# Softmax sums in an attention kernel: the additions of two of four head pairs by accumulating DMA

**Profile.** How to read it: one execution, slowest core, us unless ns; L and a number is a source line. 1 busy time by engine, 2 the same in 40 slices (tenths; PEclk the granted TensorE clock), 3 DMA queues, 4 the chain that set the end, 5 groups by cost and what they waited for, 6 DMA issues and landing times.

```text
span 649.3 us, 7713 instructions; the slowest of 8 cores (645.6 to 649.3 us)
## 1 busy us (share of the span) xinstructions
PE 578.6 (89%) x2716; PEld 351.3 (54%) x2716; DVE 533.4 (82%) x690; ACT 278.4 (43%) x353; POOL 154.3 (24%) x105
## 2 busy tenths in 40 slices
PE   1869798799899999999999999999997979949993
PEld 0657444455456555565555555555452347838872
DVE  4887888699999999999999999988899895513334
ACT  3534343444444544445445454444444514313330
POOL 1743301122132222321223223000000134333421
PEclk9969899999999999999999999999998989979997
DMA  7701215100200210031020011001009900000001
GB/s 216 239 1 34 64 33 95 52 17 18 81 17 18 65 50 17 16 82 28 22 81 18 17 49 33 0 2 33 0 1 287 328 33 1 1 1 0 1 0 69
DMA packets 15964, 34.39 MB, mean 53 GB/s; under 512 B 1456, under 2 KB 1456, under 8 KB 15920
## 3 DMA queue, kind: packets, MB, share of 16 engines
q1 hardware_dynamic: 15920, 33.85, 17.9%
HBM read 32.79 MB, written 1.05 MB: 52 GB/s over the span
## 4 chain that ended last, share of the span: by engine, by line
PE 70%; DVE 13%; issue 8%; ACT 3%; POOL 2%; DMA 1%; SPq 0%; POOLq 0%; DVEq 0%; ACTq 0%
PE w_ps L993 23%; PE acc_ps L1019 16%; PE s_ps L1008 15%; PE acc_ps L1091 6%; DVE prob L699 3%; PE acc_ps L1101 2%; PE s_ps L1101 2%; PE w_ps L973 2%; DVE sums L716 2%; DMA rows<-in_ln_bias 1%; PE acc_ps L993 1%; DVE stats L625 1%; POOL w L464 1%; ACT prob L574 1%; ACT prob L570 1%
## 5 line engine op out<-in xcount | busy, mean ns | idle before, releaser
L570 ACT ACTIVATE prob<-s_ps,top 128x1024 f32<-128x1024 f32 x115 | 128.3, 1116 | 116.2 <-PE s_ps L1008 91.2
L699 DVE TENSOR_TENSOR prob<-prob,edge 128x1024 f32<-128x1024 f32 x128 | 162.6, 1270 | 16.5 <-ACT prob L570 13.8
L716 DVE TENSOR_TENSOR sums<-sums,prob 128x1024 f32<-128x1024 f32 x120 | 148.9, 1241 | 4.2
L1008 PE MATMUL s_ps<-q,kst 64*128 64x512 f32 x768 | 125.2, 431 | 9.5 <-ACT prob L574 5.9
L1019 PE MATMUL acc_ps<-prob,v 128*64 128x512 f32 x512 | 126.0, 613 | 0.0
L425 POOL TENSOR_TENSOR rstd<-var_e,minus_half 128x1 f32<-128x1 f32 x44 | 46.6, 1060 | 291.7 <-DVE var_e L632 291.7
L1008 PEld LDWEIGHTS s_ps<-q,kst 64*128 64x128 f32 x768 | 63.4, 187 | 86.9 <-issue 41.8
L993 PE MATMUL w_ps<-zt,wkv 128*128 128x512 f32 x372 | 95.3, 404 | 0.7 <-DVE q L678 0.5
L993 PE MATMUL w_ps<-wkv,zt 128*128 128x512 f32 x336 | 84.7, 401 | 0.0
L993 PEld LDWEIGHTS w_ps<-zt,wkv 128*128 128x128 f32 x372 | 68.1, 190 | 25.0 <-issue 9.2
L464 POOL TENSOR_TENSOR w<-w_raw,w 128x1024 fp32r<-128x1024 f32 x16 | 38.3, 2397 | 160.4 <-ACT w L594 153.2
(11 more groups left out here) (112 smaller groups left out, 515.8 us busy)
## 6 DMA issues: line engine op xcount, KB each, us to landing
z<-in_x SPq DMA_DIRECT2D x32, 256.0 KB, 2.7
adj<-in_adj_t SPq DMA_DIRECT2D x16, 512.0 KB, 3.9
w_raw<-in_w SPq DMA_DIRECT2D x4, 2048.0 KB, 22.2
v<-in_Wv SPq DMA_DIRECT2D x2, 512.0 KB, 9.8
ht<-in_h_target SPq DMA_DIRECT2D x4, 256.0 KB, 10.3
sums<-in_Wq SPq DMA_DIRECT2D x2, 512.0 KB, 12.3
sums<-in_Wk SPq DMA_DIRECT2D x2, 512.0 KB, 14.0
z<-in_Wo SPq DMA_DIRECT2D x1, 1024.0 KB, 7.4
```

Source lines behind the costliest of these rows:

```text
L570: act.activation(prob[:, u % PR], s_ps[:], ACT.Exp, bias=top[:, 2, m:m + 1], scale=QSCALE).then_inc(exp_ok, 2)
L699: dve.tensor_tensor(prob[:, u % PR], prob[:, u % PR], edge[:, p % 2, j].unsqueeze(1).broadcast_to([P, 2, T]), ALU.mult).then_inc(prob_ok, 1)
L716: dve.tensor_tensor(sums[:, m], first, prob[:, u % PR], ALU.add).then_inc(added, 1)
L1008: last = pe.matmul(s_ps[:, h], kst[rows, m, b, j * P:(j + 1) * P], q[rows, m], start=(i == 0), stop=(i == 2))
```

**Timings so far.**

- time, median of 3 runs: 650.92 us (650.42 to 656.17)
- time of the profiled execution: 651.15 us
- its span, slowest core: 649.3 us (cores: 645.6 to 649.3)
- TensorE (PE) busy: 578.6 us, 89%
- VectorE (DVE) busy: 533.4 us, 82%
- ScalarE (ACT) busy: 278.4 us, 43%
- GpSimd (POOL) busy: 154.3 us, 24%
- DMA packets' share of 16 engines: 17.9%
- chain that ended last: PE 70%, DVE 13%, issue 8%, ACT 3%

**Computes.**

```python
hs = layer_norm(h_source, ln1_scale, ln1_bias)      # x, 4096 x 512
ht = layer_norm(h_target, ln1_scale, ln1_bias)      # 4096 x 512
q = (ht @ Wq + bq).reshape(T, H, HD) / sqrt(HD)     # 8 heads of 64
k = (hs @ Wk + bk).reshape(S, H, HD)
v = (hs @ Wv + bv).reshape(S, H, HD)
logits = einsum('thd,shd->hts', q, k)
logits = where(edge_mask[None] != 0, logits, -1e30) # adjacency, 4096 x 4096
probs = softmax(logits, axis=-1)
ctx = einsum('hts,shd->thd', probs, v).reshape(T, D)
ht = layer_norm(ht + ctx @ Wo + bo, ln2_scale, ln2_bias)
out = _layernorm(x + ht + gelu(ht @ W1) @ W2)
```

**Change tried.** For pairs 0 and 2 the addition into `sums` is a DMA transfer from `prob` to `sums` with an add, both in SBUF, issued by GpSimd in its own order of work. The first of a pair is a plain copy. Each waits for the one before it. For pairs 1 and 3 VectorE adds as before. The semaphore `added` becomes two, one for each way.

```diff
+    DMA_ADDS = (0, 2)
+    add_at, so_far = {}, {"dma": 0, "dve": 0}
     for u, (p, m, j) in enumerate(units):
         if u >= pv_units:
-            adds += (p, j) != (FIRST, 0)
-            add_at[u] = adds
+            by = "dma" if m in DMA_ADDS else "dve"
+            so_far[by] += 16 if by == "dma" else (p, j) != (FIRST, 0)
+            add_at[u] = (by, so_far[by])
...
+        def add_by_dma(u):
+
+            p, m, j = units[u]
+            pool.wait_ge(prob_ok, u - pv_units + 1)
+            if (p, j) == (FIRST, 0):
+                if not careful:
+                    for by, count in (w_lo_by["K", 0], w_lo_by["K", 1]):
+                        pool.wait_ge(w_lo_ok[by], count)
+                pool.dma_start(sums[:, m], prob[:, u % PR]).then_inc(added["dma"], 16)
+                return
+            pool.wait_ge(added["dma"], add_at[before(u)][1])
+            pool.dma_start(sums[:, m], prob[:, u % PR], accum_op=ALU.add).then_inc(added["dma"], 16)
...
             for c, q in tile_steps(u, 5):
                 times_scale(c + 1, q)
+            if u >= pv_units and m in DMA_ADDS:
+                add_by_dma(u)
...
-                    act.wait_ge(added, add_at[u - PR])
+                    act.wait_ge(added[add_at[u - PR][0]], add_at[u - PR][1])
...
-            if u >= pv_units and u != len(units) - 2:
+            if u >= pv_units and m not in DMA_ADDS and u != len(units) - 2:
...
-            pe.wait_ge(added, last_add(m))
+            pe.wait_ge(added[last_add(m)[0]], last_add(m)[1])
```

More of the change, by code:

```diff
@@ L253, in attempt @@
     edge_ok, scores_ok, exp_ok, prob_ok, pv_ok = (sem(n) for n in ("edge_ok", "scores_ok", "exp_ok", "prob_ok", "pv_ok"))
-    added = sem("added")
+    added = {"dve": sem("dve_added"), "dma": sem("dma_added")}
     top_ok, top_all, shift_ok = sem("top_ok"), sem("top_all"), sem("shift_ok")
@@ L279, in moments_at @@
         return [(1, 2), (1, 3)] if u == 0 else tile_steps(u, 11)
-    add_at, adds = {}, 0
+    DMA_ADDS = (0, 2)
+    add_at, so_far = {}, {"dma": 0, "dve": 0}
     for u, (p, m, j) in enumerate(units):
         if u >= pv_units:
-            adds += (p, j) != (FIRST, 0)
-            add_at[u] = adds
+            by = "dma" if m in DMA_ADDS else "dve"
+            so_far[by] += 16 if by == "dma" else (p, j) != (FIRST, 0)
+            add_at[u] = (by, so_far[by])
     for u in list(add_at):
-        if units[u][0] == FIRST and units[u][2] == 0:
+        if units[u][0] == FIRST and units[u][2] == 0 and units[u][1] not in DMA_ADDS:
             add_at[u] = add_at[u + 1]
@@ L402, in sync @@
         sp.wait_ge(pv_ok, UNITS * NC)
-        sp.wait_ge(added, adds)
+        for by in ("dve", "dma"):
+            sp.wait_ge(added[by], so_far[by])
         sp.dma_start(x_own, io["x_own"].rearrange("(q p) d -> p q d", p=P)).then_inc(x_own_in, 16)
@@ L713, in add_probs @@
             else:
-                dve.wait_ge(added, add_at[before(u)])
+                dve.wait_ge(added["dve"], add_at[before(u)][1])
                 first = sums[:, m]
-            dve.tensor_tensor(sums[:, m], first, prob[:, u % PR], ALU.add).then_inc(added, 1)
+            dve.tensor_tensor(sums[:, m], first, prob[:, u % PR], ALU.add).then_inc(added["dve"], 1)
         def score(u):
@@ L731, in score @@
                 dve.wait_ge(pv_ok, r - PR + 1)
-                dve.wait_ge(added, add_at[u - PR])
+                dve.wait_ge(added[add_at[u - PR][0]], add_at[u - PR][1])
             elif r >= 0:
```

**Forecast.** The prediction took TensorE to set the pace in the long middle. Waits along 16 chains lose 13 us, less 4 us won from VectorE's relief, giving 660 us, with 645 to 705 in 8 of 10 cases.

**Effect.** New time over old: 1.067, so slower.

The kernel takes 696.67 us (median of 10 runs, 693.84 to 713.46) against 652.39 us before (10 runs): ratio 1.067, 95% interval 1.064 to 1.070, some 44 us slower. The 713.46 us was a run in which the cores of one die had a lower granted clock, and the ratios in this document leave such runs out. The profiled execution took 694.96 us, its slowest core 693.1 us.

What follows compares the result with a forecast made beforehand.

Steps and rivals of the forecast that it cites:

- TensorE sets the pace and VectorE's relief is worth little: Long middle: TensorE busy 120.00 of 120 us, VectorE 116.98; 76 us off VectorE gains 4 us, near the end and in first units.
- The chain of four has to fit into eight units: Pairs 0 and 2: four transfers, each waiting for the one before, plus one restart must fit into 28 us.
- The length of a link: Time per adding transfer in a chain: between 3.9 us (plain 512 KB load) and 6.3 us, estimated near 6.1 us.
- the forecast's strongest case for the other side: Adding transfers: reading and writing overlap, 4.5 to 5.5 us each, nothing waits, relief near the end stands: 647 us; no separate chance.
- The room for a chain: Each of four transfers is free up to 5.9 us: 28 us for eight units less a 4.4 us restart.
- every chain was priced alike: All 16 chains: 0.2 us over the room for each of 4 transfers, 13 us lost in all.
- The tail of the range: Slow side: each microsecond of transfer length above 5.9 costs 64 us, so a long tail; slower by over 1% has chance 0.5.

**Why the prediction was right in its direction and wrong in its size.**

**The main cause.** The change puts the four additions of a pair of heads one behind the other as a chain of DMA transfers, and the waits on them account for the whole loss of 44 us. It has two parts. About 24 us come from one chain of four transfers, pair 2 of the last period, which runs while 9 MB of weights are loaded: with these four additions alone back on VectorE the kernel took 672.85 us instead of 696.67. Some 17 of the 24 us come from the 8 MB of W1 and W2: with these loads held back until the chain was done, and nothing else changed, the kernel took 680.03 us. The other part, about 22 us, comes from the rest of the chains, which have no slack: with two sums per pair as well, so that a transfer waits only for the one two before it, the kernel took 651.11 us, against 653.01 before the change. The two parts make 46 us, and VectorE's relief gives 2 back.

**TensorE sets the pace and VectorE's relief is worth little: right.** The forecast counted 4 us of gain from 76 us of work taken off VectorE. With two sums per pair and the last chain back on VectorE, so 60 of the 64 transfers still there, the kernel gained 2 us. TensorE was busy 120.00 of 120 us in the middle both before and in that run; VectorE's 98 us instead of 117 there bought nothing. Nor did all 76 us come off: VectorE's busy time fell by 51 in the changed kernel. The additions took 75 us less, but the masks took 171.5 us instead of 162.6 and the conversion of the adjacency 19.8 instead of 12.7; why they grew wasn't tested.

**The chain of four has to fit into eight units: right as a mechanism.** The exp of a unit waits for the buffer of the unit four before it, so the four transfers must keep up with the pace of the units. Giving each pair two sums, with the same bytes and the same number of transfers, took TensorE in the middle back from 112.99 to 120.00 busy us of 120, and the kernel from 696.67 to 658.95 us.

**The length of a link: estimated too long.** A link is the time from one transfer's issue to the next one's. The forecast estimated 6.1 us between bounds of 3.9 and 6.3. Alone, a link took 5.1 us. That lies within the 4.5 to 5.5 us for which the forecast's strongest case for the other side had nothing wait and the kernel come out at 647 us, and it was still lost time. Where loads of x or adjacency fell beside it, it reached 6 to 7.7 us; over the ten chains from 133 to 428 us, first to fourth issue took 15.4 to 19.5 us, which is 5.1 to 6.5 us a link.

**The room for a chain: estimated too large.** The forecast allowed 5.9 us a link, by a pace of 28 us for eight units less a restart of 4.4 us, the way from the last transfer of a chain through exp, scores, exp and mask to the next chain. The timeline of the changed kernel, units 71 and 72, shows the restart in full:

```profile
330.16 1.11 ACT L588 ACTIVATE prob<-s_ps,top 128x1024 f32<-128x1024 f32 x1 [1.28 <-DMA sums<-prob]
...
332.50 1.12 ACT L588 ACTIVATE prob<-s_ps,top 128x1024 f32<-128x1024 f32 x1 [1.23 <-PE s_ps L1026]
332.64 1.23 DVE L734 TENSOR_TENSOR sums<-sums,prob 128x1024 f32<-128x1024 f32 x1
333.78 0.74 DVE L671 SCALAR_TENSOR_TENSOR z<-rows,nm,z 128x512 f32<-128x512 f32 x1
334.44 0.68 DVE L643 BATCH_NORM_STATS2 stats<-z 128x6 f32<-128x512 f32 x1
...
335.46 1.22 DVE L717 TENSOR_TENSOR prob<-prob,edge 128x1024 f32<-128x1024 f32 x1
...
337.06 0.87 POOL L446 DMA_DIRECT2D sums<-prob  x1
```

The exp released by the fourth transfer starts at 330.16 us, the next chain's first mask ends at 336.7: 6.5 us and not 4.4, as VectorE works off its own addition and two operations of the layer norm ahead of that mask. The same 6.5 us stand ahead of units 32, 48 and 80. With 6.5 us, and the 27.3 us that units 64 to 71 take where each pair has two sums and nothing waits, the room is (27.3 - 6.5)/4 = 5.2 us a link. A link of 5.1 us just fits, and every disturbed one is paid for. The two errors nearly cancelled, which is luck: 13 us were forecast as the loss over all 16 chains, and about 22 measured on the slowest core outside the last chain. Of these, 16 fall in units 24 to 88 (10 to 15 on the other cores) and 6 at unit 119, where eight units take only 24 us and even 5.1 us a link is too long.

**The step that failed: every chain was priced alike.** The forecast counted 0.2 us over the room for each of 4 links in each of 16 chains, and so treated the last chain as one of sixteen, at 0.8 us. It cost some 24 us. In the last period 1 MB of Wo and 8 MB of W1 and W2 are loaded, and the links beside them took 13.0, 10.8 and 10.2 us instead of 5.1. With the 8 MB held back and nothing else changed, two of these links measured 5.1 us again and the kernel 680.03 us; the first of the three still took 11.7 us beside the load of Wo, whose part in it wasn't tried alone. The row for it was in the profile before, among the DMA issues, four loads of 2048 KB with 22.2 us to landing:

```profile
w_raw<-in_w SPq DMA_DIRECT2D x4, 2048.0 KB, 22.2
```

So the additions of that chain, 1.2 us each on VectorE, became transfers that three engines wait for (ScalarE's exp, GpSimd's next issue, TensorE's denominators), beside the heaviest traffic of the kernel. The Trainium skill, "DMA: Bandwidth & Descriptors", section "SWDGE vs HWDGE vs iDMA", states that transfers issued by GpSimd and by SyncE go to different queues inside each DMA engine, and that the engine takes these in turn. By that rule an adding transfer doesn't wait for all 8 MB but is slowed while they last; the links of 10 to 13 us against 28.7 us for a weight load to land agree with it.

**The tail of the range.** The forecast gave 64 us for each microsecond of link over the room, and a chance of 0.5 to slower by over 1%. The measured 696.67 us lies within its 645 to 705, but 44 us of loss is far from the 9 forecast, and more than half of it came from one chain, while that tail was reckoned with all links alike.

**What to carry to other kernels.**

An operation that is moved from a busy engine into a DMA transfer is worth what the busy engine's wait on the path was worth, which is not its busy time. If successive transfers go into one destination, price the chain link by link, with issue and landing, against the buffers' slack, and count into the restart all that the engines do in order before they reach the next link. Then look at what else the DMA queues carry in each stage: the stage with the bulk loads sets the price of the worst chain. A second accumulator took that price from 25 us to 11 here, and leaving that stage's additions on an engine took it away.

**What the runs showed of the hardware.**

An adding transfer of 512 KB within SBUF takes more of the DMA engines than a load of the same size. The profile page of the changed kernel gives both queues nearly the same bytes (packets, MB, share of the time of 16 engines):

```profile
q0 software_dynamic: 9216, 33.56, 25.7%
q1 hardware_dynamic: 15920, 33.85, 15.0%
```

The adding transfers (q0, bytes counted once) hold the engines 1.7 times as long per byte here as the loads and stores (q1), and 1.5 to 1.6 times in the four other runs with such transfers (26.3% against 17.6% for the same bytes where each pair has two sums). The Trainium skill, "Collectives: The Full Stack", section "The bandwidth ceiling: the fold count and why AG ≠ RS ≠ AR", says of collectives that an addition in the DMA path costs its second source read and not the adding itself, which makes a copy 2 times as fast by its model and 1.93 times in its measurement. The 1.5 to 1.7 here have the same sign and are smaller; two to four of the transfers are plain copies, and the loads come from another memory.

A second point is TensorE's clock. In the changed kernel, around the last chain (length, busy time of PE, PEld, DVE, ACT and POOL, then the granted clock, DMA share and GB/s):

```profile
510.00:515.00 5.00, 4.58 (x26) 1.49 (x25) 4.17 (x6) 3.23 (x6) 0.00 (x0) 1.00 0.91 270
515.00:520.00 5.00, 0.82 (x8) 0.38 (x6) 1.90 (x3) 1.77 (x3) 0.29 (x1) 0.87 1.05 338
520.00:525.00 5.00, 5.00 (x14) 1.39 (x14) 3.16 (x3) 0.00 (x0) 0.59 (x1) 0.50 0.95 282
525.00:530.00 5.00, 0.05 (x2) 0.00 (x0) 0.00 (x0) 0.00 (x0) 0.00 (x0) 0.84 1.04 313
530.00:550.00 20.00, 3.04 (x10) 1.13 (x10) 4.54 (x4) 2.53 (x4) 1.73 (x2) 0.50 0.89 275
555.00:560.00 5.00, 4.91 (x16) 1.56 (x15) 4.86 (x6) 1.02 (x2) 0.00 (x0) 1.00 0.27 54
```

After a stretch in which TensorE was busy 0.82 of 5 us, the clock stood at 0.50, the lower of its two levels (1.2 GHz and not 2.4), through 5 us of full work. It averaged 0.84 in the 5 us behind that and was back at 0.50 from 530 to 550 us, where TensorE was busy 3 of 20 us. At that level six score matmuls took 1.65 us instead of 0.96. From 500 to 540 us the granted clock averaged 0.76 in the changed kernel, busy 22 of 40 us; in the same window it was 0.87 in the kernel before and 0.89 in the run with two sums per pair and the last chain on VectorE, both busy 33 of 40. So here the long waits on transfers made the work between them slower as well.
